# A local attention step in another order, and its norms' roots begun on ScalarE

## What was changed

In a local step, x of the unit after next is transposed and shifted before the last scores of `next` instead of at the start of the next step; the exponential of the first group of `next` comes after the head copies; some VectorE and GpSimd work changes places. The roots' guess is exp(-0.5 ln(a)) on ScalarE, followed by one Newton step on VectorE, in place of the integer guess and two steps. The clamp is a scalar_tensor_tensor against a tile in place of a tensor_scalar. ScalarE's tables are loaded by hand, also in the stages ahead.

```diff
--- before.py
+++ after.py
@@ -518,14 +518,18 @@
 
     @block.scalar
     def _(act):
+        act.preload_act_table_set("sigmoid_and_others")
         act.wait_ge(route_out, 1)
         act.activation(prob[:].rearrange("p t e -> p (t e)"), ROUTER[:, 0:TILES * E], ACT.Sigmoid).then_inc(routed, 1)
+        act.preload_act_table_set("gelu_and_others")
         for c in range(E):
             act.wait_ge(hid_out, c + 1)
             act.activation(hT[:, c, :], HB[c % 4][:, 0:WINDOW], ACT.Gelu).then_inc(read_by_act, 1)
+        act.preload_act_table_set("silu_and_others")
         for c in range(HS):
             act.wait_ge(hid_out, E + c + 1)
             act.activation(gT[:, c, :], HB[c][:, 0:WINDOW], ACT.Silu).then_inc(read_by_act, 1)
+        act.preload_act_table_set("natural_log_exp_and_others")
         after.scalar(act)
 
     @block.vector
@@ -802,6 +806,7 @@
 
 
 ROOT_GAIN = 256.0 / 3.0
+FIRST_GAIN = (ROOT_GAIN / 2) ** (1 / 3)
 
 
 def local_weights(mem):
@@ -901,9 +906,10 @@
     midb = sbuf("midb", [P, D])
     st = sbuf("st", [P, 6])
     mv = sbuf("mv", [P, 2, 2])
-    first_use = sbuf("first_use", [P, WHOLES[-1]])
     lnr = sbuf("lnr", [P, 2, 2])
     minus_half = sbuf("minus_half", [P, 1])
+    floor = sbuf("floor", [P, HEADS])
+    log = sbuf("log", [P, 2, HEADS])
     xn = sbuf("xn", [P, D])
     xnT = sbuf("xnT", [P, P])
     gel = sbuf("gel", [P, FC, P])
@@ -931,7 +937,7 @@
         sem(n) for n in ("ln_step", "ln_root", "midb_done", "tables_done", "bias_ready"))
     joined, probs_done = sem("joined"), sem("probs_done")
     v_placed = sem("v_placed")
-    ROOT = 8
+    ROOT = 5
     NF = 3 + ROOT
     LN = 3
 
@@ -978,6 +984,7 @@
         for buffer in (xs, kT, qT, aT):
             pool.memzero(buffer[:]).then_inc(setup_done, 1)
         pool.memset(minus_half[:], -0.5).then_inc(setup_done, 1)
+        pool.memset(floor[:], -1e-24).then_inc(setup_done, 1)
 
     beside.scalar, beside.gpsimd = set_up, set_zeros
     layer_norm(mem, "ln4", x_in, x_all, bank, ident, None, beside, valid[:], small_loaded)
@@ -1161,7 +1168,6 @@
 
         def step(this, next):
             if keys(next):
-                transpose_x(next)
                 project_qk(next, 0)
                 project_qk(next, 1)
             if whole(this):
@@ -1200,12 +1206,15 @@
                 down(this, 0)
                 down(this, 1)
                 down(this, 2)
+            if keys(next + 1):
+                transpose_x(next + 1)
             if whole(next):
                 scores(next, GROUPS_OF(UNITS[next]) - 1)
 
         pe.wait_ge(wo_loaded, 16)
         pe.wait_ge(w2_loaded, 16 * FC)
         pe.wait_ge(band_ready, 1)
+        transpose_x(0)
         for s in range(-1, len(UNITS)):
             step(s, s + 1)
 
@@ -1247,6 +1256,16 @@
             need(act, root_step, NF * HALVES[n] if n and p == 0 else 0)
             act.activation(squares[:, p, :], QK[p % 2][:], ACT.Square).then_inc(squared, 1)
 
+        def first_root(n, half):
+
+            base = NF * (HALVES[n] + half)
+            minus_a, y = factor[:, half, 0, :], factor[:, half, 1, :]
+            act.wait_ge(root_step, base + 3)
+            act.activation(log[:, half, :], minus_a, ACT.Ln, scale=-1 / FIRST_GAIN ** 2).then_inc(root_step, 1)
+            need(act, normed, min(PIECES[n - 1] + 2 * half + 2, PIECES[n]) if n else 0)
+            act.wait_ge(root_step, base + 4)
+            act.activation(y, log[:, half, :], ACT.Exp, scale=-0.5).then_inc(root_step, 1)
+
         def exp(i, g):
             act.wait_ge(shifted, GROUPS[i] + g + 1)
             act.activation(probs[:, g, :], probs[:, g, :], ACT.Exp).then_inc(exp_done, 1)
@@ -1282,10 +1301,6 @@
             act.activation(xnT[:], MX[0][:, 0:P], ACT.Identity, scale=ln_scale[:, layer:layer + 1],
                            bias=ln_shift[:, layer:layer + 1]).then_inc(xn_copied, 1)
 
-        def load_gelu(n):
-
-            act.activation(first_use[:, WHOLES[n]:WHOLES[n] + 1], valid[:, 0:1], ACT.Gelu)
-
         def gelu(j):
             layer = UNITS[j][0]
             act.wait_ge(gate_out, WHOLES[j] + 1)
@@ -1295,8 +1310,6 @@
                                bias=bias1[0:ROWS[c], layer, 1, c:c + 1]).then_inc(gelu_done, 1)
 
         def step(this, next):
-            if keys(next):
-                shift_x(next)
             if both_blocks(this):
                 exp(this, 1)
             elif whole(this):
@@ -1310,30 +1323,39 @@
                 copy_probs(this, 1)
             if whole(next):
                 square(next, 2)
+            if keys(next):
+                first_root(next, 0)
             if whole(this):
                 copy_attn(this, 0)
                 copy_attn(this, 1)
             if whole(next):
                 square(next, 3)
-            if whole(this):
-                load_gelu(this)
             if keys(next):
                 keep_keys(next)
                 copy_values(next, 0)
                 copy_head(next, 0)
                 copy_head(next, 1)
+            if whole(next):
+                first_root(next, 1)
+            if keys(next):
                 copy_values(next, 1)
             if whole(this):
                 copy_normed(this)
+                act.preload_act_table_set("gelu_and_others")
                 gelu(this)
-            if both_blocks(next):
-                exp(next, 0)
             if whole(next):
                 copy_head(next, 2)
                 copy_head(next, 3)
+            if keys(next + 1):
+                shift_x(next + 1)
+            if whole(this):
+                act.preload_act_table_set("natural_log_exp_and_others")
+            if both_blocks(next):
+                exp(next, 0)
 
         act.wait_ge(small_loaded, 16 * N_SMALL)
-        act.wait_ge(setup_done, 5)
+        act.wait_ge(setup_done, 6)
+        shift_x(0)
         for s in range(-1, len(UNITS)):
             step(s, s + 1)
 
@@ -1366,7 +1388,7 @@
             if p % 2 == 1:
                 minus_a = factor[:, p // 2, 0, :]
                 dve.wait_ge(root_step, base + 2)
-                dve.tensor_scalar(minus_a, minus_a, -1.0, -1e-24, ALU.mult, ALU.min).then_inc(root_step, 1)
+                dve.scalar_tensor_tensor(minus_a, minus_a, -1.0, floor[:], ALU.mult, ALU.min).then_inc(root_step, 1)
 
         def root(n, half, k):
 
@@ -1376,22 +1398,13 @@
 
             base = NF * (HALVES[n] + half)
             minus_a, y, t = factor[:, half, 0, :], factor[:, half, 1, :], factor[:, half, 2, :]
-            if k == 0:
-                need(dve, normed, min(PIECES[n - 1] + 2 * half + 2, PIECES[n]) if n else 0)
             dve.wait_ge(root_step, base + 3 + k)
-            if k == 0:
-                ins = dve.tensor_scalar(y.bitcast(I32), minus_a.bitcast(I32), -0.5, float(0x5F3759DF - (1 << 30)),
-                                        ALU.mult, ALU.add)
-            elif k in (1, 4):
+            if k == 2:
                 ins = dve.tensor_tensor(t, y, y, ALU.mult)
-            elif k in (2, 5):
+            elif k == 3:
                 ins = dve.tensor_tensor(t, t, minus_a, ALU.mult)
-            elif k == 3:
-                ins = dve.scalar_tensor_tensor(y, t, 3.0, y, ALU.add, ALU.mult)
-            elif k == 6:
-                ins = dve.scalar_tensor_tensor(t, t, 40.0 / 3.0, t, ALU.add, ALU.mult)
             else:
-                ins = dve.scalar_tensor_tensor(y, t, 80.0, y, ALU.add, ALU.mult)
+                ins = dve.scalar_tensor_tensor(y, t, 3 * FIRST_GAIN ** 2, y, ALU.add, ALU.mult)
             ins.then_inc(root_step, 1)
 
         def by_window(ap):
@@ -1470,36 +1483,27 @@
                 rotate_cos(next, 1)
                 rotate_sin(next, 1)
                 sum_squares(next, 1)
-                for k in range(0, 3):
+            if whole(next):
+                rotate_cos(next, 2)
+                rotate_sin(next, 2)
+            if keys(next):
+                for k in range(2, 5):
                     root(next, 0, k)
             if whole(next):
-                rotate_cos(next, 2)
-            if keys(next):
-                for k in range(3, 6):
-                    root(next, 0, k)
-            if whole(next):
-                rotate_sin(next, 2)
-            if keys(next):
-                for k in range(6, 8):
-                    root(next, 0, k)
-            if whole(next):
+                sum_squares(next, 2)
                 rotate_cos(next, 3)
                 rotate_sin(next, 3)
-                sum_squares(next, 2)
+                sum_squares(next, 3)
             if whole(this):
                 new_mid(this)
-            if whole(next):
-                sum_squares(next, 3)
-            if whole(this):
                 ln_stats(this)
             if whole(next):
-                for k in range(0, 3):
-                    root(next, 1, k)
+                root(next, 1, 2)
+                root(next, 1, 3)
             if whole(this):
                 ln_rows(this)
             if whole(next):
-                for k in range(3, 8):
```

(14 more changed lines are left out.)

## The computation

```
def l2norm(t): return t / jnp.maximum(jnp.linalg.norm(t, axis=-1, keepdims=True), 1e-12)

def attn_layer(x, Wqkv, qs, ksc, Wo):          # 16 heads of 64, windows of 32
    q, k, v = split(x @ Wqkv)
    q = l2norm(q) * qs;  k = l2norm(k) * ksc
    q = q * cos * scale + rotate_half(q) * sin * scale
    k = k * cos * inv + rotate_half(k) * sin * inv
    return local_attention(q, k, v) @ Wo       # each window sees itself and the one before

def ffn_layer(x, g, bln, W1, b1, W2, b2):      # 128 -> 2*341 -> 128
    xn = (x - mu) / jnp.sqrt(var + 1e-05) * g + bln
    a, gate = split(xn @ W1 + b1)
    return a * jax.nn.gelu(gate, approximate=False) @ W2 + b2
```

## Where the time went without the edit

| | |
|---|---|
| time, median of 3 runs | 494.74 us (490.44 to 497.52) |
| the profiled execution's own time | 496.39 us |
| its span on the slowest core (core 0) | 494.6 us |
| spans of the 8 cores | 483.2 to 494.6 us |
| granted TensorE clock, mean of core 0 | 0.843 |
| busy: PE / VectorE (DVE) / ScalarE (ACT) / GpSimd (POOL) | 371.4 / 303.0 / 234.7 / 196.1 us |
| chain that ended last: issue / POOL / PE / DVE | 32 / 25 / 13 / 5% |

### Its profile

How to read it: one execution, slowest core, us unless ns; L and a number is a source line. 1 busy time by engine, 2 the same in 40 slices (tenths; PEclk the granted TensorE clock), 3 DMA queues, 4 the chain that set the end, 5 groups by cost and what they waited for, 6 DMA issues and landing times.

```text
span 494.6 us, 9616 instructions; the slowest of 8 cores (483.2 to 494.6 us)
## 1 busy us (share of the span) xinstructions
PE 371.4 (75%) x3608; PEld 261.8 (53%) x3608; DVE 303.0 (61%) x825; ACT 234.7 (47%) x449; POOL 196.1 (40%) x226
## 2 busy tenths in 40 slices
PE   1985993993759696876797879796779696977574
PEld 0874582682235564643465556564456465654463
DVE  2485463744839485638684949484958485939402
ACT  1241622440336565444555656466556645655431
POOL 0033000243526364525453646363636463636211
PEclk9987597897658889697797979789988979989857
DMA  5264597000020105010100050106010601020100
GB/s 168 55 168 122 165 245 238 6 1 1 0 64 1 44 1 172 1 28 2 42 26 19 4 200 1 44 2 219 2 42 3 220 1 44 1 66 1 43 3 8
DMA packets 19481, 30.63 MB, mean 62 GB/s; under 512 B 6624, under 2 KB 13931, under 8 KB 18667
## 3 DMA queue, kind: packets, MB, share of 16 engines
q1 hardware_dynamic: 19435, 30.01, 20.5%
HBM read 22.04 MB, written 0.10 MB: 45 GB/s over the span
## 4 chain that ended last, share of the span: by engine, by line
issue 32%; POOL 25%; PE 13%; DVE 5%; ACT 0%; POOLq 0%; DVEq 0%; ACTq 0%
POOL heads L1535 12%; POOL heads L1543 5%; PE bank L1074 5%; POOL probs L1549 4%; PE bank L1142 2%; PE bank L1055 2%; POOL lnr L1564 1%; PE bank L1149 1%; PE bank L1157 1%; DVE row_top L1402 1%; DVE probs L1408 1%; PE bank L1069 1%; DVE rowsum L1412 1%; DVE xn L1431 1%; PE bank L1134 1%
## 5 line engine op out<-in xcount | busy, mean ns | idle before, releaser
L1037 PE MATMUL bank<-wqkv,xs 128*128 128x512 f32 x108 | 76.4, 825 | 14.1 <-ACT xs L1243 11.8
L1535 POOL TENSOR_TENSOR heads<-kept,turned 128x512 f32<-128x512 f32 x54 | 68.1, 1272 | 27.3 <-DVE turned L1357 27.3
L1543 POOL TENSOR_TENSOR heads<-heads,factor 128x512 f32<-128x512 f32 x54 | 55.2, 1044 | 57.8 <-DVE factor L1394 57.8
L1549 POOL TENSOR_TENSOR probs<-probs,rowinv 128x512 f32<-128x512 f32 x22 | 22.6, 1043 | 86.6 <-DVE rowinv L1415 86.6
L1248 ACT ACTIVATE squares<-bank 128x512 f32<-128x512 f32 x54 | 32.0, 598 | 36.4 <-PE bank L1037 36.4
L1402 DVE TENSOR_REDUCE row_top<-bank 128x8 f32<-128x512 f32 x22 | 15.2, 692 | 54.1 <-PE bank L1074 54.1
L1351 DVE TENSOR_TENSOR kept<-bank,cos_l 128x512 f32<-128x512 f32 x54 | 37.0, 686 | 15.5 <-ACT squares L1248 15.5
L1037 PEld LDWEIGHTS bank<-wqkv,xs 128*128 128x128 f32 x108 | 23.4, 252 | 34.9 <-ACT xs L1243 15.4
L1055 PE MATMUL bank<-ident,heads 128*128 128x128 f32 x216 | 33.9, 293 | 5.1 <-POOL heads L1543 4.8
L1357 DVE TENSOR_TENSOR turned<-bank,sin_l 128x512 f32<-128x512 f32 x54 | 36.8, 681 | 0.0
L1043 PE MATMUL bank<-wqkv,xs 128*128 128x512 f32 x56 | 31.9, 654 | 6.1 <-DVE turned L1357 6.1
(11 more groups left out here) (191 smaller groups left out, 782.1 us busy)
## 6 DMA issues: line engine op xcount, KB each, us to landing
wqkv<-in_L_ffn_Wqkv SPq DMA_DIRECT2D x6, 1536.0 KB, 7.8
v_win<-v_raw SPq DMA_DIRECT2D x21, 256.0 KB, 3.1
v_win<-v_raw SPq DMA_DIRECT2D x18, 128.0 KB, 3.0
w<-in_L_ffn_W SPq DMA_DIRECT2D x6, 341.0 KB, 8.0
w_ew<-in_L_ffn_ew SPq DMA_DIRECT2D x2, 512.0 KB, 4.9
w<-in_L_ffn_W SPq DMA_DIRECT2D x2, 384.0 KB
s_wk<-in_L_xattn_W_K SPq DMA_DIRECT2D x1, 512.0 KB, 8.5
s_wq<-in_L_xattn_W_Q SPq DMA_DIRECT2D x1, 512.0 KB, 9.2
```

The source lines that it names most:

```text
L1037: pe.matmul(QK[p % 2][:], xs[:, 0:P], wqkv[:, layer % 2, first:first + 512], start=True, stop=True).then_inc(qk_out, 1)
L1535: pool.tensor_tensor(heads[:, p, :], kept[:, p, :], turned[:, p, :], ALU.add).then_inc(joined, 1)
L1543: pool.tensor_tensor(h, h, r, ALU.mult).then_inc(normed, 1)
L1549: pool.tensor_tensor(p, p, r, ALU.mult).then_inc(probs_done, 1)
```

## A guess before measuring

No engine is full in the local loop; the path from attention through the feed-forward block to the new x caps the gain. It counted 1.5 us a step over 13 steps, 19 us: 475 us, range 461 to 488 us.

## Measured

Run time went down by 3.7%.

The changed kernel takes 475.31 us, the median of 4 runs (473.79 to 482.54), against 494.32 us before (490.44 to 497.52, 4 runs). The ratio is 0.963, with a 95% interval of 0.955 to 0.971. Medians here are over all runs; ratios leave out runs in which one die was disturbed, so the two need not match to the last digit.

A forecast was written before the change was run, and what follows sets the result against it.

The forecast's parts named there:

- The joint: Where local steps meet: scores start once x is written and transposed, at about 263.1 instead of 264.4, 1.3 us.
- The earlier x: Projection follows the scores at once, taking 0.84 us and the transpose off the joint; about half should survive.
- The roots: Mid-step, GpSimd's waits of 2.81 and 1.45 us for the roots: most should go with the new root.
- the chain: New root drops three short operations and the integer guess, replaces the 793 ns clamp, adds four short ScalarE operations a step.
- the forecast's cap on the sum: Path to the new x, and x needed before the scores, cap the gain at 1.5 us a step of 3 to 4.
- The path to the new x does not pass the roots.: The path from attention through the feed-forward block to the new x was said not to pass the roots, capping the gain.
- The sum: Local stage: 1.5 us a step gained, over 13 steps 19 us, giving 475 us.
- The way to slower: GELU load right ahead of GELU delays new x, scores, copies, exponential: 0.5 us a step slower, 501 us; over 2% slower 0.06.

## Afterwards

### Why the prediction was right in its number, and where it was wrong

**The main cause.** The gain comes from one move on ScalarE: the exponential of the next unit's first group, and with it a 1.28 us table load, no longer stands ahead of the last two head copies, for which the scores wait. With that move alone in the old kernel the time was 477.5 us (0.962 of before); with that move alone undone in the changed kernel it was 500.7 us (1.011, interval 1.002 to 1.021). The whole change took 475.3 us (0.963). The scores start 0.65 us after the new x instead of 2.16 us. The move pays in two ways: the step is shorter at one clock, and TensorE, idle for less time, is granted more clock (a mean of 0.867 to 0.892 with the move alone, 0.818 to 0.845 without it on the same chip).

**The joint.** The forecast gave 1.3 us a step to the earlier scores. The scores came 1.5 us earlier behind the new x, and with this move alone in the old kernel a step at a granted clock of 1.00 fell from 24.31 to 22.73 us, by 1.58. Mechanism right, size a little low. The Trainium skill, "ScalarE: Activation LUTs", section "What ACT_TABLE_LOAD costs", puts a switch of sets at about 1283 ns and a drain of about 1380 ns. This case's loads have a mean of 1283 ns too, but the next instruction starts 1.30 us after the load began (278.02 and 279.32 in the kernel before), so no drain shows here, and the measurement decides.

**The earlier x.** The forecast expected about half of the 0.84 us wait and the transpose to survive as gain. It was nothing: with x transposed late again the changed kernel took 476.8 us (0.964). The wait went, but the next rotation begins 5.25 us after the new x with the late transpose and 5.28 us with the early one, since 3.1 us of row maxima, differences and sums on VectorE stand between scores and rotation in both.

**The roots.** The forecast said that most of GpSimd's waits of 2.81 and 1.45 us would go. This step failed too: of the 4.26 us, 3.06 are left, and of 57.8 us over the whole run 40.8. The forecast also miscounted the chain: besides the guess four short VectorE operations go and not three, and for each half of the heads two on ScalarE come, so the chain is three steps shorter. The clamp, which it listed among what is replaced, is no shorter, 833 ns against 793 ns. The new root in the old order was worth 3.5 us (490.9 us, 0.993), and the new order with the old root did as well as the whole change (0.962). So the roots hold little of the gain, as the forecast's cap on the sum had it.

**"The path to the new x does not pass the roots."** This step failed. On paper the layer norm needs no root, but two of the second root's products stand ahead of its rows in VectorE's queue and wait there for ScalarE's logarithm and exponential: the scale was ready at 268.69 and the rows started at 269.79. At one clock that costs 1.1 us a step: 22.7 us with the layer norm's rows put ahead of those products, 23.8 us in the changed kernel. Over 13 steps this would be some 14 us, an estimate; the timed kernel with the rows first gained nothing clear of noise (0.960 against 0.963, on another chip, which grants the kernel before less clock too). The old root in the new order is no way out: its step at one clock takes 23.7 us as well, because the attention's result there waits on VectorE behind the last sum of squares and its clamp, which the longer first root holds up.

**What was left out: the clock.** The sum counted waits alone, 1.5 us in each of 13 steps, 19 us, and 19.0 us came. But at one clock the changed kernel's step is only 0.5 us shorter (24.31 to 23.76), about 7 us over 13 steps, an estimate. In the step that the forecast read, the old kernel ran at a mean clock of 0.87 and took 26.20 us; its step at 1.00 took 24.31 us. How much the clock gave is read from dummy products in the old idle time, with nothing moved: they raised the mean clock from about 0.85 to between 0.904 and 0.910 and brought the old kernel to 486.2 us (0.981). The changed kernel, at 0.909 to 0.912, took 475.3 us. So about 8 of the 19 us are clock and about 11 are not. The profiled executions say much the same: from the first new x to the last the median core takes 319 us in the old kernel, 313 in the filled one and 305 in the changed one, 6 us of clock and 8 of order and roots; the rest of the 17 to 18 us by which the spans fell, 3 to 4 us, lies ahead of the first new x. No run shows what that is: the cores of one execution differ by up to 8 us there, and the tables loaded by hand in the earlier stages were not tried alone. The Trainium skill, "TensorE: Matmul & The Clock Gate", section "What's actually happening", has the idle array at 1.2 GHz and the busy one at 2.4 GHz; the projections behind the joint agree, 3.50 us at a mean granted clock of 0.56 after the idle time and 1.98 us at 1.00 without it.

So the number was met because a term that was missing (the clock, some 8 us) made up for one that was given back (the layer norm's wait) and one that never came (the earlier x). That the sum comes out right to the microsecond is luck.

**The way to slower.** The forecast feared the GELU table load right ahead of GELU. It costs nothing: GELU starts 0.97 us after the gate products start, with the load there (271.81 to 272.78) and without it (285.18 to 286.15), because the load runs beside the products. The slower side was real elsewhere: with the other new parts but the exponential left ahead of the copies, the kernel was 1.1% slower than before.

**What stays open.** The old kernel with only the exponential moved has a shorter step at one clock (22.73 us) than the changed kernel (23.76 us), yet its time is the same within the intervals. It ran on another chip, and that chip grants less: the kernel before had a mean clock of 0.818 to 0.845 there, against 0.848 to 0.857 on the one where the other parts were timed. But the kernel before took only 1.2 us longer there, so how much of the shorter step that hides is not known; the two kernels were not run on one chip.

### What to carry to other kernels

In a software pipeline look at what stands, in one engine's own order, ahead of the copy that the next matmul waits for; a table load and an exponential that nobody waits for yet cost 1.6 us a step there. Before the value of a wait is worked out, read the granted clock of the stretch: here the idle time on TensorE was paid twice, once as itself and once in slower products behind it (3.50 us and not 1.98 for four projections). Work that fills the idle time and does nothing else tells the two apart; here it gave 8 of 19 us. One step at full clock is not enough to tell the length of all, as a step behind a slow one can be 1 us shorter. And when work is handed to a second engine and back, what follows the hand-back in the first engine's queue waits too, even if it needs nothing of it: 1.1 us a step here.

### What the runs showed of the hardware that was not expected

Adding 8 products of 128x128 a step to a kernel made it faster, 486.2 against 494.4 us. A VectorE operation of 128x16 elements took 621 to 971 ns (median 757, core 4) as a clamp against a tile, and 607 to 1282 ns (median 751, core 0) as a clamp against a constant, while a product of the same size in the same chain took 175 ns. The form does not explain it, but the traces show what the clamp waits for: it begins while GpSimd joins the rotated parts, and it ends when such a join ends. In the changed kernel, core 4, a join ends at 260.93 and the clamp at 260.97:

```profile
259.66 1.27 POOL L1539 TENSOR_TENSOR heads<-kept,turned 128x512 f32<-128x512 f32 x1 [0.23 <-DVE turned L1379]
260.21 0.76 DVE L1391 SCALAR_TENSOR_TENSOR factor<-factor,floor 128x16 f32<-128x16 f32 x1
```

All 216 clamps of the changed kernel (27 on each core) end 28 to 37 ns after a GpSimd operation ends, and all 216 of the kernel before 28 to 89 ns. So the length of the clamp is what was left of GpSimd's operation. A kernel with the join moved away from the clamp was not run.
